# Weight chunks of a gated feed-forward block: loaded and cast whole, or in halves

### Which function is being tuned?

```python
def _L0_ffn_ref(x, w1_w, w1_s, w2_w, w2_s, h1_w, h1_s, h2_w, h2_s, w3_w, w3_s):
    # x: tokens x 1024; w1, w2: 4096 x 1024; h1, h2: 4096 x 4096; w3: 1024 x 4096
    def _tlin(x, w, s):
        return jnp.einsum('bsi,oi->bso', x, w) * s
    h = jax.nn.silu(_tlin(x, w1_w, w1_s)) * _tlin(x, w2_w, w2_s)
    h = jax.nn.gelu(_tlin(h, h1_w, h1_s), approximate=False)
    h = jax.nn.gelu(_tlin(h, h2_w, h2_s), approximate=False)
    return _tlin(h, w3_w, w3_s)

x = _layernorm(x + _L0_attn_ref(x, wq, wk, wv, wo), axis=-1)
x = _layernorm(x + _L0_ffn_ref(x, w1_w, ...), axis=-1)
```

### What does the change do?

Each load of a weight chunk becomes two, of 1024 columns each (4 KB per partition and row in place of 8), with a semaphore of its own for each half of each slot. ScalarE casts an h1 or h2 chunk in two instructions of 1024 columns, each of which waits for its half, and each half of the next load into that slot waits for the cast of the half that it replaces. VectorE's casts of w12 and w3 stay whole and wait for both halves, and both halves of a load that replaces such a chunk wait for the whole cast. `weight_sums` waits for both casts.

```diff
@@ -219,9 +219,11 @@
 
     WRF = WR[:].bitcast(F32)
 
-    def wst(n):
+
+    def wst(n, e=0, k=2):
         i = SLOT[n]
-        return WST[:, i * CH:(i + 1) * CH] if i < 2 else WRF[:, (i - 2) * CH:(i - 1) * CH]
+        w, o = (WST, i * CH) if i < 2 else (WRF, (i - 2) * CH)
+        return w[:, o + e * 1024:o + (e + k) * 1024]
 
     def wr1(c):
         return WR[:, ((c + 3) % NB) * CH:((c + 3) % NB + 1) * CH]
@@ -280,19 +282,21 @@
                 h, c = n // PER_HALF, n % PER_HALF
                 src = (w12[c] if c < 32 else h1[c - 32] if c < 96 else
                        h2[c - 96] if c < 160 else w3[c - 160])
-                if n < NS:
-                    s_.wait_ge(s_kc, 2)
-                elif c == 165 or c == 166:
-                    s_.wait_ge(s_pr, 224 * (h + 1))
-                else:
-                    ph, pc = BEFORE[n] // PER_HALF, BEFORE[n] % PER_HALF
-                    if pc < 32:
-                        s_.wait_ge(s_cast, 48 * ph + pc + 1)
-                    elif pc < 160:
-                        s_.wait_ge(s_wc, 128 * ph + pc - 31)
+                for e in range(2):
+                    if n < NS:
+                        s_.wait_ge(s_kc, 2)
+                    elif c == 165 or c == 166:
+                        s_.wait_ge(s_pr, 224 * (h + 1))
                     else:
-                        s_.wait_ge(s_cast, 48 * ph + pc - 127)
-                s_.dma_start(out=wst(n), in_=src).then_inc(s_wl[SLOT[n]], 16)
+                        ph, pc = BEFORE[n] // PER_HALF, BEFORE[n] % PER_HALF
+                        if pc < 32:
+                            s_.wait_ge(s_cast, 48 * ph + pc + 1)
+                        elif pc < 160:
+                            s_.wait_ge(s_wc, 2 * (128 * ph + pc - 32) + e + 1)
+                        else:
+                            s_.wait_ge(s_cast, 48 * ph + pc - 127)
+                    s_.dma_start(out=wst(n, e, 1), in_=src[:, e * 1024:(e + 1) * 1024]).then_inc(
+                        s_wl[SLOT[n]][e], 16)
 
             def load_xnat(t):
                 s_.dma_start(out=xnat(t), in_=xn[t * 128:(t + 1) * 128, :]).then_inc(s_xn[t], 16)
@@ -661,12 +665,13 @@
 
             def cast_unit(h, n):
                 c = PER_HALF * h + 32 + n
-                s.wait_ge(s_wl[SLOT[c]], 16 * LOADS[c])
                 if n >= 3:
                     wait_unit(s, h, n - 3)
                 else:
                     s.wait_ge(s_m1, chunk_done(h, (28, 30, 31)[n]))
-                s.copy(wru(n, 0, 4), wst(c)).then_inc(s_wc, 1)
+                for e in range(2):
+                    s.wait_ge(s_wl[SLOT[c]][e], 16 * LOADS[c])
+                    s.copy(wru(n, 2 * e, 2), wst(c, e, 1)).then_inc(s_wc, 1)
 
             def stage1(h):
                 for m in range(64):
@@ -781,7 +786,8 @@
 
             def cast(h, c):
                 n = PER_HALF * h + c
-                v.wait_ge(s_wl[SLOT[n]], 16 * LOADS[n])
+                for e in range(2):
+                    v.wait_ge(s_wl[SLOT[n]][e], 16 * LOADS[n])
                 if c >= 160:
                     wait_unit(v, h, 124 + (c - 160) // 5)
                     v.tensor_copy(w3b(c - 160), wst(n)).then_inc(s_cast, 1)
@@ -930,7 +936,7 @@
 
             def weight_sums(h, n):
                 N = 128 * h + n + 1
-                v.wait_ge(s_wc, N)
+                v.wait_ge(s_wc, 2 * N)
                 total(wru(n, 4, 2), wru(n, 0, 2), wru(n, 2, 2), ALU.add).then_inc(s_wa, 1)
                 total(wru(n, 6), wru(n, 0), wru(n, 1), ALU.add)
                 v.wait_ge(s_wa, N)
```

More of the change, by code:

```diff
@@ L208, in build @@
     s_tv = sem("s_tv")
-    s_wl, s_cast = sems("s_wl", 4), sem("s_cast")
+    s_wl, s_cast = [sems(f"s_wl{i}_", 2) for i in range(4)], sem("s_cast")
     s_m1, s_sil, s_hv = sem("s_m1"), sem("s_sil"), sem("s_hv")
```

### What did one profiled run look like?

The page is one execution under the profiler, slowest core; times in us unless marked ns, Lnnn a source line. Parts: engine busy times, 40 slices in busy tenths (PEclk is TensorE's granted clock), DMA queues, the critical chain, the costliest instruction groups (busy, mean ns, idle before and its releaser), DMA issues.

```text
span 2471.1 us, 31974 instructions; the slowest of 8 cores (2467.3 to 2471.1 us)
## 1 busy us (share of the span) xinstructions
PE 2364.6 (96%) x11678; PEld 1114.9 (45%) x11678; DVE 1250.4 (51%) x2219; ACT 912.3 (37%) x940; POOL 0.7 (0%) x7
## 2 busy tenths in 40 slices
PE   4568999999999999999999999999999999999998
PEld 3554444444444444444444444444444444444443
DVE  3335565545454755454444545445454754545444
ACT  1003442344444444444401222344444444444311
POOL 0000000000000000000000000000000000000000
PEclk8669999999999999999999999999999999999999
DMA  9998776444545454555485444454545454444573
GB/s 319 344 343 265 244 232 197 154 170 171 176 166 187 154 187 160 184 173 182 171 298 179 169 153 152 149 184 158 186 169 182 160 182 173 175 171 171 187 247 119
DMA packets 66185, 478.18 MB, mean 194 GB/s; under 512 B 7344, under 2 KB 7472, under 8 KB 16752
## 3 DMA queue, kind: packets, MB, share of 16 engines
q1 hardware_dynamic: 57392, 441.80, 52.1%
q10 hardware_dynamic: 8640, 34.34, 4.3%
HBM read 457.24 MB, written 18.87 MB: 193 GB/s over the span
## 4 chain that ended last, share of the span: by engine, by line
PE 86%; DMA 7%; DVE 5%; issue 1%; ACT 1%; ACTq 0%; DVEq 0%; SPq 0%
PE P L462 59%; PE P L392 17%; PE P L474 9%; DMA R<-xg 7%; DVE S L899 2%; DVE S L1027 1%; DVE WR L899 1%; ACT WR L669 0%; DVE T L899 0%; PE P L368 0%; PE P L329 0%; DVE R L842 0%; DVE P L899 0%; PE P L544 0%; PE P L353 0%
## 5 line engine op out<-in xcount | busy, mean ns | idle before, releaser
L462 PE MATMUL P<-S,WR 128*128 128x512 bf16 x5120 | 1189.7, 379 | 3.2 <-DVE WR L899 2.1
L899 DVE TENSOR_TENSOR WR<-WR 128x512 bf16<-128x512 bf16 (+1 forms) x1024 | 434.0, 486 | 683.1 <-ACT WR L669 682.8
L462 PEld LDWEIGHTS P<-S,WR 128*128 128x128 bf16 x5120 | 500.4, 98 | 608.9 <-issue 6.7
L669 ACT CAST WR<-WST 128x2048 bf16<-128x2048 f32 x256 | 484.7, 1896 | 519.4 <-PE P L462 287.2
L462 PE MATMUL P<-R,WR 128*128 128x512 bf16 x2048 | 525.6, 379 | 1.1 <-ACT R L704 1.1
L392 PE MATMUL P<-R,WR 128*128 128x512 bf16 x2048 | 446.2, 379 | 2.9 <-DVE WR L793 2.0
L462 PEld LDWEIGHTS P<-R,WR 128*128 128x128 bf16 x2048 | 200.2, 98 | 243.3 <-issue 2.1
L392 PEld LDWEIGHTS P<-R,WR 128*128 128x128 bf16 x2048 | 198.8, 98 | 244.7 <-issue 8.7
L704 ACT ACTIVATE R<-P,SC 128x512 bf16<-128x512 f32 x256 | 169.9, 687 | 299.0 <-DVE P L899 299.0
L474 PE MATMUL P<-S,R 128*128 128x512 bf16 x1024 | 221.3, 379 | 0.0
L684 ACT ACTIVATE T<-P,SC 128x512 f32<-128x512 f32 x128 | 86.9, 687 | 273.7 <-PE P L392 273.6
(11 more groups left out here) (75 smaller groups left out, 497.1 us busy)
## 6 DMA issues: line engine op xcount, KB each, us to landing
WST<-h SPq DMA_DIRECT2D x256, 1024.0 KB, 6.2
WST<-w SPq DMA_DIRECT2D x84, 1024.0 KB, 6.3
R<-xg SPq DMA_DIRECT2D x31, 2048.0 KB, 22.3
WR<-w SPq DMA_DIRECT2D x12, 1024.0 KB, 11.1
R<-x1s ACTq DMA_DIRECT2D x16, 512.0 KB, 5.0
y<-R ACTq DMA_DIRECT2D x15, 512.0 KB, 3.8
S<-xn SPq DMA_DIRECT2D x8, 512.0 KB, 21.8
R<-xn ACTq DMA_DIRECT2D x8, 512.0 KB, 5.8
```

What stands on the lines that cost most here:

```text
L462: mm = t.matmul(bank(pi, j), wru(n, b)[:, i * 128:(i + 1) * 128], operand(st, f, 4 * u + i), start=(u == 0 and i == 0), stop=(u == 3 and i ...
L669: s.copy(wru(n, 0, 4), wst(c)).then_inc(s_wc, 1)
L899: return v.tensor_tensor(out, a, b, op)
```

### How long did it take before?

| what | value |
|---|---|
| time, median of 3 runs | 2473.17 us (2473.12 to 2474.93) |
| the profiled execution's own time | 2472.63 us |
| its span on the slowest core (2467.3 to 2471.1 us over all cores) | 2471.1 us |
| TensorE (PE) busy | 2364.6 us, 96% |
| VectorE (DVE) busy | 1250.4 us, 51% |
| ScalarE (ACT) busy | 912.3 us, 37% |
| load of an h1 or h2 chunk, 256 of 1024.0 KB, issue to landing | 6.2 us median |
| ScalarE idle ahead of the casts until a load had landed | 229.6 us, 51 times |
| ScalarE idle ahead of the casts until a unit's products were done | 287.2 us, 77 times |
| granted TensorE clock, mean of the slowest core | 0.978 |
| granted clock from 420 to 800 us and from 800 to 1200 us | 1.00 and 1.00 |

### What did the forecast say?

TensorE was taken as the bound in the hidden layers, with loads and casts off the path. Only the turn from h1 to h2 added time: 2473.2 + 0.8 = 2474.0 us, range 2472.0 to 2475.8.

### Faster or slower?

Run time stayed within half a per cent, up by 0.21%.

The change made the kernel slower: 2479.11 us median of 21 runs against 2474.46 us, ratio 1.0021 (95% interval 1.0014 to 1.0028).

The account below looks back on a forecast made before the run.

Parts of the forecast that it names:

- TensorE is the bound: Hidden layers: a unit of 28 products takes about 6.04 us; PE's waits are only 2.1 us and 1.9 us.
- faster loads and earlier casts bring nothing there: Hidden layers: half loads start about 0.95 us earlier and casts begin on landed halves, all off the path.
- the strongest way to a slower kernel: ScalarE's longer casts delay copy and gelus in all 64 quarters: 64 x 0.2 = 14 us, 2487 us; chance of slower 0.05.
- The term that was summed, +0.8 us: Turn from h1 to h2: longer casts push VectorE's long sums back about 0.4 us, once per half of the tokens.
- two casts of 1024 columns at 2 x 1056 ns: ScalarE, h1 and h2: a pair costs about 2112 ns against 1896 ns whole, 0.2 us more per unit.
- the 55 us of the forecast: Extra ScalarE time from 512 casts of 1024 columns in place of 256 of 2048, off the path in nearly every quarter.
- so nothing is gained there: w12 and w3 layers: casts still need both halves, so no gain; no cost was counted for their halved loads.
- loads land in time: Hidden layers: a pair of slots has 12.1 us per turn; a load takes 6.2 us and a cast 1.9 us.

### Why was the prediction wrong?

**What was right.** The forecast said that in the hidden layers TensorE is the bound and that faster loads and earlier casts bring nothing there. That held: with h1 and h2 in halves alone the hidden layers took 776.6 us per half of the tokens against 776.4. The same number rules out what the forecast named as the strongest way to a slower kernel, 0.2 us lost in each of the 64 quarters, 14 us in all. ScalarE's idle time ahead of the casts only changed its name: with the change, 14.8 us until a load had landed in place of 229.6, and 483.6 us until products were done in place of 287.2.

**The term that was summed, +0.8 us, was not there.** The forecast priced two casts of 1024 columns at 2 x 1056 ns, 0.2 us more than one of 2048, and let two such pairs push VectorE's long sums at the turn from h1 to h2 back by 0.4 us. An instruction of 1024 columns did take 1043 ns, but one begins before the one ahead of it has ended: four back to back took 3.87 us where two whole ones had taken 3.84. Over the whole run the halved casts cost ScalarE 21 us more, not the 55 us of the forecast. The two waits of TensorE at the turn stayed at 0.57 and 1.08 us.

**The step that failed: loads of w3 in halves were taken to cost nothing.** The forecast said that the casts of w12 and w3 need both halves, "so nothing is gained there", and looked no further: that loads land in time it had read from the hidden layers alone, at 6.2 us per load. The page before had a row that says otherwise of w3: its loads into WR took 11.1 us from issue to landing.

```profile
WR<-w SPq DMA_DIRECT2D x12, 1024.0 KB, 11.1
```

The layer with w3 has another bound close by. Of its 16 chunks only five are issued ahead of its first product (1244.6 us), the DMA engines are full while the others come (share 1.00 from 1260 to 1285 us), and the last cast ended only 2.6 us before TensorE needed it. Read in half rows, 4 KB out of each row of 8 KB, the chunks came late: the slowest core moved 311 GB/s in place of 342, its last cast then ended 2.2 us too late, and that layer took 112.9 us in place of 110.5.

**The main cause, shown.** It is the w3 loads that take half rows, 4 KB out of each row of 8 KB, where the DMA engines are full. With w3 loaded whole again and the rest of the change kept, the kernel took 2475.4 us (the change 2479.0, the kernel before 2474.4), and that layer 110.5 us on every core. With the w3 loads in halves alone it took 2477.2 us, and 111.7 to 112.8 us for that layer on five cores. Neither the size of the packets nor the number of loads makes the difference: with w3 laid out as two blocks per chunk, one load in 4 KB packets moved 339 to 349 GB/s in the same stretch, and two loads with two semaphores 337 to 345, with that layer at 110.5 us on every core in both. These two kernels ran on another chip than the half rows did, but that chip was not the faster one with whole rows: in the hidden layers a packet of 8 KB took 372 to 425 ns there (mean on each core, w3 in two blocks), against 367 to 395 with w3 alone in half rows.

**The loss falls unevenly within a pair.** With the change the cores of a pair (0 and 1, 2 and 3, and so on) ended 4.1 us apart (median over its runs, by the spans), with w3 alone in halves 3.6 us, and before 1.1 us. In the profile after, the layer's loss fell on one core of each pair: 3.0, 0.4, 2.1 and 2.4 us, and the smallest on the pair whose cores entered the layer already 3.4 us apart. With w3 alone in halves it was one core of three pairs (1.2, 1.6 and 2.3 us) and both cores of the fourth (2.1 and 2.3 us), which entered 0.4 us apart. The time is that of the slowest core, so it pays for this spread. This fits two cores that fetch through something they share and lose less when they come one after the other, but no run tests it. The Trainium skill, HBM Reference, section Specifications, says that the two cores of a domain share its bandwidth, about 358 GB/s for each when both stream; the 342 to 349 GB/s that all eight cores moved at once before agree with it.

**What stays open.** The profiled core lost 6.3 us of span, and the w3 layer has 2.4 of it. Another 1.8 us lies ahead of the first layer, where the start of that layer (mean over the cores) ranged from 228.2 to 229.8 us over eight traces, those of the experiments included, so it is no effect of the change that can be told from chance. Another 1.8 us goes with a granted clock of 0.58 from 231 to 234 us, after short stops of TensorE: part of that stretch ran at the lower level, 1.2 GHz. The kernel before shows the same loss in the first layer on one core, the change on two, and on a third core a wait of 2.15 us for VectorE costs as much. With w3 whole the other halves (w12, h1, h2) added 1.0 us in the medians, about the 0.9 us by which the kernel with w3 in two blocks, without a late cast, lies above its own kernel before. Whether they make the w3 loss larger is not settled: the whole change lost 5.2 us, w3 alone in halves 2.8 us. The change itself with every weight laid out in blocks was not run.

### What carries over to other kernels?

Before a load is split, look at the stretches where the DMA engines are full, not at the median landing time of the commonest loads: there a loss of rate moves the last load, and the distance between its landing and its first use is all the slack there is (2.6 us here, counted from the end of the last cast). If a chunk is to be loaded in parts, lay it out in memory so that each part is one block; with parts cut out of longer rows the DMA engines moved 3 to 9% less here than with blocks in packets of the same size, core by core. Faster handing on of buffers to an engine that waits off the path only moves its idle time.

### What did the runs show of the hardware?

- Rate by what is read, DMA engines full, all eight cores at work, 1260 to 1285 us: w3 in whole rows of 8 KB 336 to 349 GB/s (342 to 349 in the kernel before, 336 to 345 with halves elsewhere), in blocks of 4 KB rows 337 to 349 (on another chip), in half rows of 4 KB at a pitch of 8 KB 312 to 327. Each counts the core's other loads in the stretch as well, 0 to 46 GB/s. Half rows are slower where the engines are not full, too: in the hidden layers (share 0.51 before, 0.61 with the change) a 4 KB packet took 205 to 228 ns with the change (mean on each core), an 8 KB packet before 365 to 383. The Trainium skill, DMA: Bandwidth & Descriptors, section Latency and other measured facts, has HBM copies that slow down with the row pitch, from a pitch of 512 KiB up, and says that its reason is an inference; here a pitch of 8 KB with half of each row read lost 4 to 10% against whole rows in the kernel before, core by core. Why is not shown by these runs.
- With w3 in loads of 64 partitions with whole rows, two for each chunk, core 6 moved 233 GB/s with the DMA engines full, 170 of them in the queue of these loads. The Trainium skill, SBUF — State Buffer, section Door 1: The DMA port swizzle (why [64,N] ≈ [32,N]), says that the bandwidth depends on how many of the 16 ports the partitions reach; the trace agrees in direction, and shows nothing of the ports.
- Loads of 512 KB and of 1 MB, both in 4 KB packets from blocks, moved nearly the same: 337 to 345 and 339 to 349 GB/s.
- Casts of ScalarE overlap: 1043 ns each, but 3.87 us for four in a row.
